# One exponential block in eight is loaded by ScalarE's DMA queue instead of SyncE's

**Trace summary.** How to read it: one execution, slowest core, us unless ns; L and a number is a source line. 1 busy time by engine, 2 the same in 40 slices (tenths; PEclk the granted TensorE clock), 3 DMA queues, 4 the chain that set the end, 5 groups by cost and what they waited for, 6 DMA issues and landing times.

```text
span 6153.1 us, 153041 instructions
## 1 busy us (share of the span) xinstructions
PE 4335.8 (70%) x34809; PEld 3724.4 (61%) x34828; DVE 4199.3 (68%) x13075; ACT 2583.7 (42%) x8398; POOL 4187.5 (68%) x4299
## 2 busy tenths in 40 slices
PE   2543799998666666653333335888888788898887
PEld 2322799998655555533333334777777677777776
DVE  7999777777666666644434446777777667777776
ACT  0322788886333333331111113444444444444443
POOL 0576666664777777737777775777777657777774
PEclk7666555555555555565555555555555555555555
DMA  3333455554222222211111112111111311111113
GB/s 128 117 105 102 121 137 138 139 136 105 43 41 41 41 41 41 37 55 26 26 26 26 26 26 26 26 26 26 26 26 26 23 25 26 26 26 26 26 26 22
DMA packets 595916, 328.85 MB, mean 53 GB/s; under 512 B 222328, under 2 KB 529585, under 8 KB 595820
## 3 DMA queue, kind: packets, MB, share of 16 engines
q0 software_dynamic: 137024, 129.39, 12.4%
q1 hardware_dynamic: 444972, 189.53, 11.8%
q10 hardware_dynamic: 13824, 8.78, 0.5%
HBM read 245.12 MB, written 82.18 MB: 53 GB/s over the span
## 4 chain that ended last, share of the span: by engine, by line
POOL 27%; issue 23%; PE 17%; DVE 12%; DMA 9%; SPq 9%; ACT 1%; DVEq 1%; POOLq 0%; ACTq 0%
POOL xg L575 26%; SPq L652 8%; DMA xg<-conv_nodes,gidx 7%; PE PS L787 5%; PE PS L778 3%; DVE qT_all L1527 2%; DVE qT_all L1528 2%; PE PS L1001 1%; PE PS L768 1%; PE PS L810 1%; PE PS L898 1%; SPq L659 1%; PE PS L796 1%; DMA big<-edges_by_source 1%; DMA xg<-relation_nodes,gidx 1%
## 5 line engine op out<-in xcount | busy, mean ns | idle before, releaser
L575 POOL DMA_INDIRECT xg<-conv_nodes,gidx x1808 | 1708.6, 945 | 651.3 <-issue 464.9
L552 POOL DMA_INDIRECT edges_by_destination<-row,slot_i x810 | 880.9, 1087 | 604.4 <-ACT slot_i L1068 373.6
L575 POOL DMA_INDIRECT xg<-relation_nodes,gidx x832 | 785.3, 944 | 342.2 <-issue 247.5
L575 POOL DMA_INDIRECT xg<-source_part,gidx x832 | 805.1, 968 | 292.6 <-issue 252.3
L1832 DVE TENSOR_TENSOR OUT<-OUT,PS 128x65 f32 (+1 forms) x1664 | 370.1, 222 | 763.7 <-PE PS L1001 542.1
L787 PE MATMUL PS<-xg,sort_b 128*128 128x66 f32 x3616 | 879.4, 425 | 3.5 <-DVE sort_b L1914 3.5
L1001 PE MATMUL PS<-xg,sort_b 128*128 128x64 f32 x1664 | 408.6, 427 | 642.6 <-DMA xg<-relation_nodes,gidx 328.4
L787 PEld LDWEIGHTS PS<-xg,sort_b 128*128 128x128 f32 x3616 | 813.3, 330 | 43.5 <-issue 31.4
L1001 PEld LDWEIGHTS PS<-xg,sort_b 128*128 128x128 f32 x1664 | 370.6, 328 | 681.2 <-issue 640.8
L898 PE MATMUL PS<-qT_all,xg 128*128 x3024 | 729.2, 423 | 42.7 <-DVE xg L1742 41.5
L898 PEld LDWEIGHTS PS<-qT_all,xg 128*128 128x128 f32 x3024 | 688.9, 333 | 57.9 <-issue 56.9
(11 more groups left out here) (348 smaller groups left out, 8762.0 us busy)
## 6 DMA issues: line engine op xcount, KB each, us to landing
big<-edges_by_source SPq DMA_DIRECT2D x1512, 64.0 KB
edges_by_source<-sort_a SPq DMA_DIRECT2D x125, 320.0 KB, 3.0
xg<-conv_nodes,gidx POOLq DMA_INDIRECT x1808
edges_by_destination<-feat SPq DMA_DIRECT2D x1, 15688.0 KB, 44.5
rows<-edges_by_destination SPq DMA_DIRECT2D x208, 74.0 KB
xg<-source_part,gidx POOLq DMA_INDIRECT x832
xg<-relation_nodes,gidx POOLq DMA_INDIRECT x832
edges_by_destination<-row,slot_i POOLq DMA_INDIRECT x810
```

The lines of the kernel that those rows point to most:

```text
L552: pool.indirect_dma_start(out=t_edge1[:, :], in_=row1[:, j, c * RF:(c + 1) * RF], in_offset=None, out_offset=bass.IndirectOffsetOnAxis(ap= ...
L575: pool.indirect_dma_start(out=xg[:, g.ring, j, cols], out_offset=None, in_=table[:, :], in_offset=bass.IndirectOffsetOnAxis(ap=gidx[:, g.r ...
```

**Starting point.**

- median of 3 runs: 6157.23 us (6154.38 to 6161.17)
- the profiled execution: 6154.88 us, span 6153.1 us
- cells stage: first block issue at 632.0 us, last weights at 1504.0 us
- busy in 1000 to 1200 us: PE 189.50, DVE 155.24, ACT 171.15, POOL 138.24 us
- granted TensorE clock there: 0.50, the 1.2 GHz level
- DMA engines busy there: 0.53 of the time, 137 GB/s
- waits of 640 to 1500 us: L1742 for the blocks: 118.8 us, 112 times
- the same: the Relu L1100 for the counts L890: 104.4 us, 209 times
- two address reads of SyncE in a row, five groups apart: start at 1103.74 and 1115.22 us
- a packing of ScalarE: its first instruction, the Square behind it: start at 1000.61 and 1001.07 us

**Reference program.**

```python
def _L0_gnn_ref(H, row, col, num_nodes):
    norm = jnp.sqrt(jnp.sum(H * H, axis=1, keepdims=True))
    Hn = H / jnp.maximum(norm, EPS)
    scores = jnp.sum(Hn[row] * Hn[col], axis=1)
    m = jax.ops.segment_max(scores, row, num_segments=num_nodes)
    e = jnp.exp(scores - m[row])
    s = jax.ops.segment_sum(e, row, num_segments=num_nodes)
    attn = e / s[row]
    return jax.ops.segment_sum(attn[:, None] * H[col], row, num_segments=num_nodes)

x = _layernorm(x + _L0_gnn_ref(x, src, dst, 3125), axis=-1)
# ... three more layers: messages with a GRU, relations, two attention convolutions
```

**Patch.** In slots with an odd number (every second group), SyncE issues three blocks instead of four. ScalarE issues the fourth: six groups ahead of its use, between the Squares and the Relu of a step, it reads that block's address from SBUF, waits until the slot is free, and starts the transfer. The first such blocks are issued before the stage begins, once the stored exponentials have landed.

```diff
+        expo_all = t_edge0.rearrange("a b -> (a b)")[0:NPAD * NPAD]
+        expo_all_bytes = expo_all.bitcast(mybir.dt.uint8)
+        expo_bytes = big[:, 0:EXPO_RING * S].bitcast(mybir.dt.uint8).rearrange("p (n s) -> p n s", n=EXPO_RING)
...
             def load_expo(g, slot, at_blocks):
                 wait_done(sp, Cells.weights, g, back=EXPO_RING)
                 sp.nop(nofuse=True)
-                for j in range(G):
+                for j in range(G - slot % 2):
                     sp.dma_start(expo_bytes[:, slot, j * 4 * P:(j + 1) * 4 * P], expo_all_bytes[ds(at_blocks[j], P * P * 4)].rearrange("(p c) -> p c", c=4 * P))\
                         .then_inc(s_expo[slot], 16)
...
+            def last_block(g):
+                slot, _ = expo_slot(g)
+                if slot % 2 == 0:
+                    return
+                at_block = act.value_load(code_blocks[0:1, ds(g.k * G + (G - 1), 1)], min_val=0, max_val=(NT * NT - 1) * P * P * 4)
+                wait_done(act, Cells.weights, g, back=EXPO_RING)
+                act.nop(nofuse=True)
+                act.dma_start(expo_bytes[:, slot, (G - 1) * 4 * P:G * 4 * P],
+                              expo_all_bytes[ds(at_block, P * P * 4)].rearrange("(p c) -> p c", c=4 * P))\
+                    .then_inc(s_expo[slot], 16)
+
             def cell_step(at):
                 if at(2):
                     distances(at(2))
+                if at(6):
+                    last_block(at(6))
                 if at(2):
                     sources(at(2))
+            for i in range(STAGE):
+                act.wait_ge(s_stored[i], 16 * len(range(i, CHUNKS, STAGE)))
             act.wait_ge(s_code, 1)
+            for c in range(4):
+                last_block(Group(c, c, 0))
```

More of the change, by code:

```diff
@@ L623, in store_chunk @@
                              stage[:, n % STAGE, :].rearrange("p (s c) -> p s c", c=P)).then_inc(s_stored[n % STAGE], 16)
-            expo_all = t_edge0.rearrange("a b -> (a b)")[0:NPAD * NPAD]
-            expo_all_bytes = expo_all.bitcast(mybir.dt.uint8)
-            expo_bytes = big[:, 0:EXPO_RING * S].bitcast(mybir.dt.uint8).rearrange("p (n s) -> p n s", n=EXPO_RING)
             expo_blocks = expo_all.rearrange("(d s p c) -> d p s c", s=NT, p=P, c=P)
```

**Estimate beforehand.** The limit in the cells stage was to move from SyncE, 2.30 us a group, to ScalarE, 2.325 us: 0.02 x 378 = 8 us more. The forecast was 6165 us, range 6115 to 6195 us.

**After the run.** About level: a run takes 0.31% more time than it did.

The kernel took 6178.55 us (median of 6 runs, 6174.54 to 6186.71) against 6159.2 us before (median of 6 runs): a ratio of 1.0031, interval 1.0017 to 1.0044. From the first to the last Relu of the cells stage the timelines show 861.2 us before (638.62 to 1499.77) and 880.4 us after (640.27 to 1520.68). These 19.3 us inside the stage are the whole difference of the medians. The two profiled executions are another 10 us apart outside the stage, which is within the spread of one kernel's runs (6153.62 to 6173.16 us before).

The account below looks back on a forecast made before the run.

Parts of the forecast that it names:

- SyncE's queue sets the pace before: Cells stage, 632 to 1504 us: SyncE's loads take 2.30 us a group, 868 us for 378 groups; VectorE and TensorE wait behind.
- The sum given for it: SyncE's queue: twenty issues of about 0.38 us spaced 0.47 us plus one 1.20 us address read, given as 11.48 us per five groups.
- Relief of 60 us, down to TensorE's 2.14 us a group: Cells stage: one issue in eight less brings SyncE to 2.06 us a group; TensorE's 2.14 us then limits, saving 60 us.
- The read and the issue cost ScalarE 0.6 to 0.7 us in every second group, so it sets 2.32 to 2.37 us: ScalarE between last Square and Relu: a moved load takes 0.95 to 1.05 us, partly hidden, adding 0.30 to 0.35 us a group.
- hiding: ScalarE, between last Square and Relu: only some 0.34 us of a moved load's read and issue hide behind the Square.
- ScalarE's own attribute load costs about 0.05 us a group, as before: ScalarE in the cells stage: issuing its own load adds about 0.05 us to its average group.
- The terms as given, 1.87, 0.46 in three groups of ten and 0.05: ScalarE's group before the moved load: undisturbed work 1.87 us, packing 0.46, own load's issue 0.05; given as about 2.02 on average.
- The strongest other side, reads and issues hidden and 6105 us: ScalarE's sequencer runs ahead, hiding most of both; TensorE sets 2.15 to 2.18 us a group, about 6105 us; chance of faster 0.31.

**Why the forecast of slower was right, and its reason mostly wrong.**

The kernel became 19 us slower, ratio 1.0031, where 8 us slower with a range of 6115 to 6195 us was forecast. The direction came out by luck: what the forecast counted, taken without the cause that it left out, made the kernel 33.7 us faster (6123.59 against 6157.24). The main cause of the loss is that the code of ScalarE's loop over the cells is fetched anew in every pass (91 packets of code in the stage instead of 10): at each of 16 jumps back ScalarE stops for some 2.4 us. With the same change and a loop of 10 groups instead of 20, the kernel took 6123.59 us, 55.0 us less than the change's 6178.55, and faster than before by 0.59%.

- **SyncE's queue sets the pace before: right.** The lines of that queue make up most of the chain of waits before, its issues of blocks alone 54.6%. With the eighth block left out on SyncE and loaded by nobody, the kernel took 6092.41 us against 6157.24. The sum given for it, twenty issues at 0.47 us and a read of 1.20 us, makes 10.6 us and not 11.48; the 11.48 us are the measured distance of two reads, and the rest is waits and register work between the groups of issues.
- **Relief of 60 us, down to TensorE's 2.14 us a group: right.** Without the eighth block 64.8 us less were measured, 56.9 of them inside the stage, with 42.8 us for twenty groups.
- **The read and the issue cost ScalarE 0.6 to 0.7 us in every second group, so it sets 2.32 to 2.37 us: wrong, too high.** Without the code fetch the change ran at 2.21 us a group, against 2.14 in the kernel in which nobody loads the block. That is 24.4 us in the stage (828.7 against 804.3), and 31.2 us in the kernels' times (6123.59 - 6092.41), of which the 7 us outside the stage aren't explained. The read alone was longer than assumed, 0.45 us instead of 0.28, and the issue 0.34 instead of 0.22. But hiding was underestimated, which was put at 0.34 us: with the loop of 10 groups half of the reads begin within 0.14 us of the first Square's start, three Squares early. There the Relu behind a moved load starts 0.61 us (median) after the last Square's start, against 0.42 us in the groups without one. Half of them thus lose some 0.2 us at most, and only a quarter 0.48 us or more, whatever the Relu then waited for, where 0.6 to 0.7 in each was forecast.
- **ScalarE's own attribute load costs about 0.05 us a group, as before: wrong.** That term was taken over from the kernel before. With block loads in the same queue its issue takes 0.484 us instead of 0.216, and with the loop of 10 groups ScalarE idles 29.3 us behind it. Its idle time ahead of the Relus that is put down to ScalarE itself is less, 19.7 us. How the 24.4 us divide between the two wasn't measured, since ScalarE has some slack. (The terms as given, 1.87, 0.46 in three groups of ten and 0.05, make 2.06 and not 2.02 us.)
- **Not in the forecast: the code fetch.** It costs 55 us. The measured 2.37 us a group (some 47.5 / 20) agrees with the forecast for ScalarE by coincidence: 2.21 is what TensorE's 2.14 becomes with ScalarE's delays, and 3.3 us in twenty groups come from the fetch. The step that failed is to count what instructions take and not where they lie.
- **The strongest other side, reads and issues hidden and 6105 us: half true.** Most of them are hidden, but without the fetch the kernel took 6123.59 us, not 6105.

The sum, by the times of the runs: -64.8 (SyncE relieved), +31.2 (ScalarE charged), +55.0 (code fetched again) = +21.4 us, where 19.4 was measured; the 2 us between them are the difference of the kernel before in the two comparisons (6157.24 and 6159.2). Inside the stage, by one trace of each kernel, the same three steps are -56.9, +24.4 and +51.7 = +19.2 us.

That the fetch is not tied to the DMA or the read is shown on the kernel before. With 128 satisfied waits (64 instructions) in the loop, and also with the same 64 instructions ahead of it and the body as it was, the code packets in the stage rose from 10 to 91 and ScalarE paused for 49.1 and 44.1 us (in the second case 4.8 of them before the loop began). There the kernel took only 5 us more (1.0015, 1.0000 to 1.0030) and 0.6 us more (1.0011, 0.9998 to 1.0023), both too small to be told from none, since SyncE set the pace and ScalarE had 0.3 us of slack in each group (104.4 us of waits for TensorE in 378 groups). So the same pause is nearly free beside a slower engine and dear once that engine is relieved.

The Trainium skill, page "Runtime: NRT & Kernel Launch", section "Instruction fetch mechanics", says that code is prefetched only in sequence and that a taken branch whose target lies outside the present window of two blocks stops the sequencer for a fetch. The runs agree: between the branch and the next record 2.5 to 3.2 us pass where code is fetched and 0.3 us where it isn't, and a body of 315 instructions runs without the fetch in one place and with it 64 instructions further on. The size of the window isn't measured here.

**What to carry to other kernels.**

Before work is added to an engine's unrolled loop, look at the packets of the instruction queue in that stage and at pauses of the engine put down to "issue" once a pass; a few dozen instructions more, or the same loop at another place, can bring them. Here an unroll of half the length removed them, and cost nothing in the kernel before (ratio 0.9998). And when the engine that sets the pace is relieved, the slack of the others goes with it: what they lose at no cost today has to be counted at full price tomorrow. Count, too, that instructions already in a queue can take longer once others are added to it.

**What the runs showed of the hardware that was not expected.**

- The issue of ScalarE's attribute load took 0.216 us (median) as long as ScalarE's queue carried nothing else, also where nobody loaded the eighth block, and 0.489 us once it carried the block loads too (0.484 us with the loop of 10 groups). It is part of what the change charges ScalarE with; why it doubles stays open.
- A read of one address took 0.45 us in ScalarE's queue in this stage (274 to 489 ns), against 0.28 us for a read of the same kind in a later stage.
- Pauses of ScalarE of 44 and 49 us in sum cost 1 to 5 us in the kernel before, and those of 38 us cost 55 with the change (52 inside the stage).
- Two satisfied waits are put into one instruction (128 of them added 64 records), and 80 empty instructions left no record and no further packet of code (10, as before), so they don't lengthen the code.
